# A two-layer fused transformer kernel: TensorE runs products without use in three known pauses

## The chip, the cores and the metric
The kernel runs on one NeuronCore of a Trainium2 chip. TensorE multiplies, VectorE (DVE), ScalarE (ACT) and GpSimd (POOL) do the rest, SyncE (SP) starts most DMA transfers. Each engine works through its own instructions in order and waits for the others by semaphores. The metric is the time of one execution on the device in microseconds (us).

## What is computed
Eight images and eight texts make eight sequences of 36 + 128 = 164 tokens of width 192, which go through two layers. Cut to what matters:

```python
h = tokens(x)                                   # norm of the image, 1x1 conv, patches @ proj_w.T + pos
h = concatenate([h, txt], axis=1)               # (8, 164, 192)
h = h + attn0(layernorm(h))                     # 12 heads of 16, softmax
h = h + ffn0(layernorm(h))                      # 16 experts of 512, top 2, and a shared part of 1024
h = h + attn1(layernorm(h))                     # 12 heads of 64, causal
h = h + ffn1(layernorm(h))                      # 8 experts of 192, top 2, and a shared part of 768
# each ffn: routed = sum over the two chosen experts of gate * (silu(x@w1) * (x@w3)) @ w2
#           shared = (silu(x@sw1) * (x@sw3)) @ sw2
```

## The kernel before
The program is written per engine, the order of each engine by hand. The 1312 rows of h stay in SBUF as H, in 16 tiles of 82 rows, two for each sequence.
TensorE goes through: the tokens (sums for the norm, patches by weights, transposes back at line 516); attention0, where each period of a hand-written schedule brings one more sequence in; the first half of the shared part of layer 0 (shared), in which products for the routing table are mixed; experts(0), the routed part; the second half of shared; then the same for layer 1 with attention(1).

Two places have a pause of TensorE by their dependences. Behind the tokens, DVE adds the token products to the position part (add_tokens, line 1376, four calls, semaphore tk_done), takes the statistics of the first sequence, GpSimd makes the inverse root, DVE makes xn (line 1553), and only then TensorE transposes xn (turn_x, line 779), ACT copies it to xT (line 1184), and the projections to q and k start; DVE copies them to kT and qT (line 1605).

In front of each routed part, rows of the normed input are gathered in the order of the experts, 128 a tile. DVE makes the table (rows_of, semaphore rows) while TensorE still works on the shared part, then adds the finished shared part to H (lines 1828 and 1825, semaphore d_used), and only then copies the first two columns of the table (line 1895); GpSimd issues the gathers by them (fetch, line 2009), and they land in xs. TensorE transposes a tile (turn, line 983), ACT copies it to xsT, TensorE multiplies by the expert's two matrices (up) and, one tile later, by the third (down); ACT copies the result to ys and GpSimd scatters it to DRAM (store, line 2016). The order on TensorE is turn 0, turn 1, up 0, turn 2, up 1, down 0, turn 3, up 2, down 1, and so on. fetch(j) waits for the transposes of tile j - 2, and on GpSimd's queue fetches and stores alternate, each with a small addition ahead of it (carry_waits, line 2002).

PSUM bank 7 holds token transposes at first, k and the logits in attention0, and the sums of the routing table in the shared part; in a routed part nothing uses it.

Of the kernel before, what the change touches and what calls it, by code (L numbers as in the profile page):

```python
# [32 lines left out]
P = N // 2  # L33
# [3 lines left out]
G = 3  # L37
# [73 lines left out]
MADE = 17  # L111
# [18 lines left out]
def build(nc, a, out):  # L130
    L = [layer_shapes(0), layer_shapes(1)]
    with ExitStack() as ctx:
        def sb(name, shape, dt=F32):
            return ctx.enter_context(nc.sbuf_tensor(name, shape, dt))

        def sem(name):
            return ctx.enter_context(nc.semaphore(name))

        ps = ctx.enter_context(nc.psum_tensor("ps", [128, 8, 512], F32))  # L140
# [10 lines left out]
        ident_b = sb("ident_b", [P, P], BF16)  # L151
        mask_b = sb("mask_b", [P, G, P], BF16)
# [131 lines left out]
        const_made = sem("const_made")  # L284
# [204 lines left out]
        def _(pe):  # L489
            def mm(o, l, r, start=True, stop=True):  # L490
                return nc.tensor.matmul(o, l, r, start=start, stop=stop, skip_group_check=True)  # L491

            pe.wait_ge(const_made, 1)
            pe.wait_ge(tk_sum, 1)
# [479 lines left out]
            def experts(i):  # L975
                c, m = L[i], S[i]

                def turn(j, u, k, first):
                    pe.wait_ge((m.xs0, m.xs1)[u], 16 * (k + 1))
                    if not first:  # L980
                        pe.wait_ge(m.xsT_made, j)
                    for n in range(2):
                        x_ = nc.tensor.transpose(ps[0:KC, 0, n * SLOTS:(n + 1) * SLOTS], xs[u][:, n * KC:(n + 1) * KC], ident)  # L983
                    x_.then_inc(m.xs_T, 1)

                def up(j, u, k, first):
                    pe.wait_ge(m.xsT_made, j + 1)
                    if not first:
                        pe.wait_ge(m.hg_made, j - 1)
                    for w in range(2):  # L990
                        pe.wait_ge(((m.w1_0, m.w1_1), (m.w3_0, m.w3_1))[w][u], 16 * (k + 1))
                        for n in range(c.nch):
                            for q in range(2):
                                x_ = mm(ps[0:c.mc, 1 + 2 * w + u, n * SLOTS:(n + 1) * SLOTS], w13[i][u][w][:, q, n * c.mc:(n + 1) * c.mc],
                                        xsT[u][:, q, :], q == 0, q == 1)
                        x_.then_inc((m.gate_full, m.h_full)[w], 1)

                def down(j, u, k, first):
                    pe.wait_ge((m.w2_0, m.w2_1)[u], 16 * (k + 1))
                    pe.wait_ge(m.hg_made, j + 1)  # L1000
                    if not first:
                        pe.wait_ge(m.y_copied, j - 1)
                    for n in range(c.nch):
                        x_ = mm(ps[:, 5 + u, 0:D], hg[u][0:c.mc, n, :], w2[u][0:c.mc, n, :], n == 0, n == c.nch - 1)
                    x_.then_inc(m.y_full, 1)

                def two_tiles(k, first):

                    turn(2 * k, 0, k, False)
                    up(2 * k - 1, 1, k - 1, first)  # L1010
                    down(2 * k - 2, 0, k - 1, first)
                    turn(2 * k + 1, 1, k, False)
                    up(2 * k, 0, k, False)
                    down(2 * k - 1, 1, k - 1, first)

                pairs = pe.value_load(more_pairs[i][:, :], min_val=c.least_pairs - 2, max_val=c.nt // 2 - 2) + 2
                pe.wait_ge(m.gu_used, BEFORE * c.sch)
                pe.wait_ge(m.d_used, 4 * BEFORE)
                turn(0, 0, 0, True)
                turn(1, 1, 0, False)  # L1020
                up(0, 0, 0, True)
                two_tiles(1, True)
                with pe.Fori(2, pairs) as k:
                    two_tiles(k, False)
                up(2 * pairs - 1, 1, pairs - 1, False)
                down(2 * pairs - 2, 0, pairs - 1, False)
                down(2 * pairs - 1, 1, pairs - 1, False)
                pe.wait_ge(m.y_copied, 2 * pairs)

            pe.wait_ge(tk_done, 4)  # L1030
            for i in range(2):
                if i == 0:
                    attention0()
                else:
                    images()
                shared(i, 0, None)
                pe.wait_ge(S[i].tile_ids, 2)
                experts(i)
                if i == 0:
                    turn_x, images = attention(1)  # L1040
                    shared(0, 1, turn_x)
                else:
                    shared(1, 1, None)
# [1135 lines left out]
```

## Time and profile before

| | us |
|---|---|
| median of three runs | 916.04 |
| the three runs | 910.83, 916.04, 916.3 |
| the profiled execution | 908.7 |
| its span, first to last instruction | 906.9 |
| mean granted clock of TensorE, share of full | 0.954 |
| TensorE busy, matmul / weight load | 833.2 / 741.7 |
| DVE busy | 432.8 |
| ACT busy | 272.6 |
| POOL busy | 207.1 |

The span is what the rows count in; 1.8 us of the execution lie around it. TensorE is busy for 92% of the span, but a busy record of a matmul runs from its start to a modelled end, and is as long as the clock is slow. The granted clock is that of TensorE as the chip's records have it: 1.00 is 2.4 GHz and 0.50 is 1.2 GHz, so a value between says how much of a stretch was spent at each.

### The profile page before, as it was taken

What the parts mean: (1) busy time and instruction counts of PE and PEld (TensorE: products, weight loads), DVE (VectorE), ACT (ScalarE), POOL (GpSimd) and SP (SyncE); (2) the same over time, 40 slices, a digit from 0 to 9 for tenths busy, and PEclk for the clock granted to TensorE, in tenths of its full rate; (3) what the DMA queues carried; (4) which work ended last, traced back from release to release, by engine and by line L of the source; (5) the groups of instructions that cost most, each with busy time, mean ns of one, the idle gap of its engine ahead of it and who ended that gap; (6) DMA issues with size and microseconds to landing.
All of it is one profiled execution on the core that took longest, in us unless ns stands there. A gap on an engine that the chain in (4) does not pass through costs nothing.

```text
span 906.9 us, 18809 instructions
## 1 busy us (share of the span) xinstructions
PE 833.2 (92%) x6618; PEld 741.7 (82%) x6618; DVE 432.8 (48%) x1100; ACT 272.6 (30%) x846; POOL 207.1 (23%) x369
## 2 busy tenths in 40 slices
PE   3789898779979999999989999999999989799998
PEld 2767776569979999999968888878878879788897
DVE  6668887447511111114553656656655526412134
ACT  2023333333212222221121533533532533133310
POOL 0112322310034444420000012012013010268610
PEclk9989999779989999999987999999999979899999
DMA  6300000024159999952020000000000000167651
GB/s 185 105 1 1 13 8 7 12 62 121 28 147 267 274 268 272 271 148 58 21 59 1 7 1 7 6 0 6 6 0 6 7 7 27 44 184 220 187 115 38
DMA packets 37691, 72.43 MB, mean 80 GB/s; under 512 B 5876, under 2 KB 25345, under 8 KB 37348
## 3 DMA queue, kind: packets, MB, share of 16 engines
q1 hardware_dynamic: 25924, 46.91, 19.4%
q10 hardware_dynamic: 6720, 14.55, 5.5%
q0 software_dynamic: 4992, 10.23, 4.0%
q8 instruction: 35, 0.57, 0.3%
q14 instruction: 20, 0.16, 0.1%
HBM read 63.54 MB, written 8.13 MB: 79 GB/s over the span
## 4 chain that ended last, share of the span: by engine, by line
PE 79%; DVE 8%; issue 5%; DMA 3%; POOL 2%; ACT 2%; POOLq 0%; ACTq 0%; DVEq 0%
PE ps L491 74%; DVE qT L1594 3%; PE ps L620 3%; DVE ET L1566 2%; DMA xs<-normal_rows,from_row 2%; POOL xs L2009 1%; PE ps L983 1%; POOL carrier L2002 1%; ACT OT L1105 0%; DMA w<-in_xp 0%; DVE xn L1589 0%; ACT w L1055 0%; POOL expert_out L2016 0%; PE ps L656 0%; PE ps L779 0%
## 5 line engine op out<-in xcount | busy, mean ns | idle before, releaser
L491 PE MATMUL ps<-xsT,w 96*128 96x128 f32 (+1 forms) x1280 | 156.9, 281 | 0.0
L491 PEld LDWEIGHTS ps<-xsT,w 96*128 96x128 f32 (+1 forms) x1280 | 151.8, 189 | 0.3
L1879 DVE TENSOR_TENSOR hg<-sg,ps 128x512 f32<-128x512 f32 (+1 forms) x52 | 29.3, 563 | 173.8 <-PE ps L491 151.6
L491 PE MATMUL ps<-xT,wqk 96*128 96x164 f32 (+1 forms) x576 | 91.1, 316 | 1.3 <-ACT xT L1184 1.3
L491 PEld LDWEIGHTS ps<-xT,wqk 96*128 96x128 f32 (+1 forms) x576 | 86.9, 199 | 6.2 <-issue 5.4
L491 PE MATMUL ps<-wd,gT 128*82 128x192 f32 x448 | 81.6, 327 | 0.0
L2009 POOL DMA_INDIRECT xs<-normal_rows,from_row x52 | 50.9, 978 | 97.0 <-DVE from_row L1895 87.4
L491 PE MATMUL ps<-kT,qT 32*82 32x164 f32 (+2 forms) x768 | 71.0, 293 | 2.1 <-ACT Ex L1197 1.3
L1076 ACT ACTIVATE Ex<-ps,nb 82x82 f32<-82x82 f32 (+1 forms) x192 | 66.4, 360 | 18.1 <-DVE nb L1440 17.6
L491 PEld LDWEIGHTS ps<-wd,gT 128*82 128x82 f32 x448 | 68.1, 152 | 4.1
L491 PE MATMUL ps<-ET,V 82*64 82x82 f32 (+1 forms) x384 | 64.2, 296 | 3.6 <-ACT OT L1105 3.6
L1438 DVE TENSOR_REDUCE top<-ps 82x3 f32<-82x246 f32 x64 | 34.0, 531 | 63.0 <-PE ps L491 63.0
L1236 ACT ACTIVATE sg<-ps 128x328 f32<-128x328 f32 x56 | 24.8, 443 | 127.8 <-PE ps L491 127.8
L491 PEld LDWEIGHTS ps<-kT,qT 32*82 32x82 f32 (+1 forms) x768 | 58.8, 152 | 5.1 <-issue 3.5
L491 PEld LDWEIGHTS ps<-ET,V 82*64 82x64 f32 x384 | 47.6, 145 | 18.0 <-issue 6.4
L491 PE MATMUL ps<-w,hg 128*128 128x192 f32 (+1 forms) x320 | 61.2, 329 | 0.7 <-DMA w<-in_we_down 0.7
L1959 POOL TENSOR_TENSOR ve<-mv,eps 82x2 f32<-82x2 f32 x16 | 3.1, 192 | 253.3 <-DVE mv L1470 180.6
L1808 DVE TENSOR_TENSOR gT<-sg,ps 128x328 f32<-128x328 f32 x56 | 27.6, 492 | 65.7 <-ACT sg L1236 65.6
L491 PE MATMUL ps<-wo,OT 128*82 128x192 f32 x288 | 56.4, 356 | 1.3 <-ACT OT L1105 0.7
L2016 POOL DMA_INDIRECT expert_out<-ys,to_row x52 | 51.9, 998 | 21.2 <-issue 19.5
L491 PE MATMUL ps<-wv,xT 96*82 96x384 f32 (+1 forms) x192 | 56.2, 442 | 0.0
L491 PEld LDWEIGHTS ps<-wo,OT 128*82 128x82 f32 x288 | 47.3, 168 | 8.1 <-issue 2.8
(216 smaller groups left out, 1403.2 us busy)
## 6 DMA issues: line engine op xcount, KB each, us to landing
w<-in_we_gate SPq DMA_DIRECT2D x28, 384.0 KB, 4.7
w<-in_we_up SPq DMA_DIRECT2D x28, 384.0 KB, 4.9
w<-in_we_down ACTq DMA_DIRECT2D x28, 384.0 KB, 4.1
w<-in_we_gate SPq DMA_DIRECT2D x24, 144.0 KB
w<-in_we_up SPq DMA_DIRECT2D x24, 144.0 KB
w<-in_we_down ACTq DMA_DIRECT2D x24, 144.0 KB
normal_rows<-xn SPq DMA_DIRECT2D x16, 120.0 KB
XN<-expert_out SPq DMA_DIRECT2D x4, 480.0 KB
```

The costliest lines, as they stand in the source:

```text
L491: return nc.tensor.matmul(o, l, r, start=start, stop=stop, skip_group_check=True)
L620: x_ = nc.tensor.transpose(bank[:, at:at + P], Ex[g % 2][:, s, n, kc * P:(kc + 1) * P], ident[0:P, 0:P])
L983: x_ = nc.tensor.transpose(ps[0:KC, 0, n * SLOTS:(n + 1) * SLOTS], xs[u][:, n * KC:(n + 1) * KC], ident)
L1076: x_ = nc.scalar.activation(Ex[g % 2][:, s, n, 0:kl], ps[0:P, RING + j % 4, n * kl:(n + 1) * kl], ACT.Exp, bias=nb[:, (2 * g + s) % 4, n:n ...
L1236: nc.scalar.activation(sg[u][:, 0:2 * N], ps[:, u, 0:2 * N], ACT.Silu).then_inc(S[i].silu, 1)
L1438: nc.vector.tensor_reduce(top[:, r, :], ps[0:P, RING + j % 4, 0:G * kl].rearrange("p (h k) -> p h k", h=G), AX.X, ALU.max).then_inc(m.nbc, 1)
L1566: x_ = nc.vector.tensor_reduce(tops[:, s, 64 * j:64 * j + 64].rearrange("p (g r) -> p g r", g=2)[:, :, 16:16 + G], ps[0:P, QUAD + 2 * j:QU ...
L1594: nc.vector.reciprocal(O_rec, ps[:, PS_X, 0:3 * N].rearrange("p (k n) -> p k n", k=3)).then_inc(m.rsc, 1)
L1808: nc.vector.tensor_tensor(gT[:, job % 4, :], sg[u][:, 0:2 * N], ps[:, 2 + u, 0:2 * N], ALU.mult).then_inc(m.gu_used, 1)
L1879: nc.vector.tensor_tensor(hg[u][0:c.mc, 0:c.nch, :], sg[u][0:c.mc, 0:w].rearrange("p (c n) -> p c n", c=c.nch), ps[0:c.mc, 3 + u, 0:w].rea ...
L2009: nc.gpsimd.indirect_dma_start(out=xs[u][:, :], out_offset=None, in_=Xd[i], in_offset=bass.IndirectOffsetOnAxis(ap=from_row[u][:, 0:1], ax ...
L2016: nc.gpsimd.indirect_dma_start(out=Ys[i], out_offset=bass.IndirectOffsetOnAxis(ap=to_row[u][:, 0:1], axis=0), in_=ys[u][:, :], in_offset=N ...
```

## The change
A new function idle_products(n) issues n products of the bf16 identity (ident_b, 82 x 82) by the bf16 causal mask (mask_b, 82 x 246) into bank 7 of PSUM, where nobody reads them. It is called three times on TensorE: 24 products behind the tokens, once the fourth add_tokens is done (tk_done) and the constants exist (const_made); and 32 in front of each of the two routed parts, once the shared part is added (d_used) and the routing table made (rows, which frees bank 7). No semaphore is set by them, and no other engine's instructions change.

```diff
@@ -491,6 +491,11 @@
                 return nc.tensor.matmul(o, l, r, start=start, stop=stop, skip_group_check=True)
 
 
+            def idle_products(n):
+
+                for _ in range(n):
+                    mm(ps[0:P, 7, 0:G * P], ident_b[:, :], mask_b[:, :, :])
+
@@ -1016,6 +1021,8 @@
                 pe.wait_ge(m.gu_used, BEFORE * c.sch)
                 pe.wait_ge(m.d_used, 4 * BEFORE)
+                pe.wait_ge(m.rows, 2)
+                idle_products(32)
                 turn(0, 0, 0, True)
                 turn(1, 1, 0, False)
                 up(0, 0, 0, True)
@@ -1028,6 +1035,8 @@
                 pe.wait_ge(m.y_copied, 2 * pairs)
 
             pe.wait_ge(tk_done, 4)
+            pe.wait_ge(const_made, MADE)
+            idle_products(24)
             for i in range(2):
```

TensorE's instructions from the token transposes (line 516 before, 521 after) to the first scores, before:

```order
L516 MATMUL ps<-consts,kT 36x96 x16
L779 MATMUL ps<-consts,xn 96x82 x4
L491 MATMUL ps<-xT,wqk 128x164 x12
L491 MATMUL ps<-kT,qT 82x164 x12
L491 MATMUL ps<-wv,xT 82x192 x4
```

and with the change:

```order
L521 MATMUL ps<-consts,kT 36x96 x16
L491 MATMUL ps<-mask_b,ident_b 82x246 x24
L784 MATMUL ps<-consts,xn 96x82 x4
L491 MATMUL ps<-xT,wqk 128x164 x12
L491 MATMUL ps<-kT,qT 82x164 x12
L491 MATMUL ps<-wv,xT 82x192 x4
```

The 24 products stand between the two groups of transposes; what follows keeps its order.

TensorE at the start of the first routed part, from the last products of the shared part (wd, gT) to the first expert products (xsT, w), before:

```order
L491 MATMUL ps<-wd,gT 82x192 x12
L1016 TENSOR_LOAD more_pairs
L1016 ISA x2
L983 MATMUL ps<-consts,xs 96x128 x4
L491 MATMUL ps<-xsT,w_0 128x128 x16
```

and with the change:

```order
L491 MATMUL ps<-wd,gT 82x192 x12
L1021 TENSOR_LOAD more_pairs
L1021 ISA x2
L491 MATMUL ps<-mask_b,ident_b 82x246 x32
L988 MATMUL ps<-consts,xs 96x128 x4
L491 MATMUL ps<-xsT,w_0 128x128 x16
```

The 32 products stand in front of the transposes of the first two tiles. In layer 1 it is the same, with 8 expert products a tile instead of 16.

## Rows read from the trace of the kernel before
**Rows 1.** The page: shares of the chain that ended last; costliest group of instructions.
```profile
PE 79%; DVE 8%; issue 5%; DMA 3%; POOL 2%; ACT 2%; POOLq 0%; ACTq 0%; DVEq 0%
...
L491 PE MATMUL ps<-xsT,w 96*128 96x128 f32 (+1 forms) x1280 | 156.9, 281 | 0.0
```
**Rows 2.** Stretches: length, busy (x) PE, PEld, DVE, ACT, POOL, clock, DMA share, GB/s.
```profile
254.00:262.00 8.00, 7.49 (x40) 7.48 (x41) 0.56 (x2) 1.30 (x4) 2.23 (x4) 0.57 0.27 74
468.00:492.00 24.00, 23.19 (x108) 19.99 (x109) 9.28 (x26) 7.72 (x40) 0.88 (x2) 0.57 0.00 1
...
786.00:794.00 8.00, 6.95 (x36) 6.69 (x37) 0.79 (x4) 1.84 (x5) 3.46 (x6) 0.57 0.29 75
...
804.00:808.00 4.00, 4.00 (x23) 3.86 (x22) 0.64 (x3) 0.57 (x2) 1.40 (x4) 0.62 0.39 109
```
**Rows 3.** Timeline from the tokens to the projections: start, duration, instructions, idle before.
```profile
27.84 1.45 DVE L1376 TENSOR_TENSOR H<-ps,cmat 36x384 f32<-36x384 f32 x3
...
30.14 0.46 PE L779 MATMUL ps<-consts,xn 82*96 82x82 f32 x4 [2.75 <-DVE xn L1553]
...
31.27 5.26 PE L491 MATMUL ps<-xT,wqk 96*128 96x164 f32 x24 [0.67 <-ACT xT L1184]
...
40.73 1.95 PE L491 MATMUL ps<-xT,wqk 96*128 96x164 f32 x12 [0.61 <-ACT xT L1184]
```
**Rows 4.** Timeline at the start of the first routed part.
```profile
248.50 1.20 DVE L1828 TENSOR_TENSOR H<-ps,H 82x384 f32<-82x384 f32 x2 [2.35 <-PE ps L491]
...
253.35 0.39 PE L983 MATMUL ps<-consts,xs 128*96 128x128 f32 x2 [4.31 <-DMA xs<-normal_rows,from_row]
...
254.51 0.66 PE L983 MATMUL ps<-consts,xs 128*96 128x128 f32 x2 [0.77 <-DMA xs<-normal_rows,from_row]
254.54 0.97 POOL L2009 DMA_INDIRECT xs<-normal_rows,from_row  x1 [0.45 <-issue]
...
254.97 6.59 PE L491 MATMUL ps<-xsT,w 96*128 96x128 f32 x32
261.39 0.39 PE L983 MATMUL ps<-consts,xs 128*96 128x128 f32 x2
261.61 3.74 PE L491 MATMUL ps<-xsT,w 96*128 96x128 f32 x32
265.19 1.47 PE L491 MATMUL ps<-w,hg 128*128 128x192 f32 x8
```
**Rows 5.** Timeline around the start of the second routed part.
```profile
778.51 1.21 PE L491 MATMUL ps<-V,XN 82*128 82x72 bf16 x32
...
781.74 1.39 DVE L1825 SCALAR_TENSOR_TENSOR H<-ps,alpha,H 82x192 f32<-82x192 f32 x4 [0.57 <-PE ps L491]
...
783.48 1.05 POOL L2009 DMA_INDIRECT xs<-normal_rows,from_row  x1 [36.52 <-DVE from_row L1895]
...
786.34 0.40 PE L983 MATMUL ps<-consts,xs 128*96 128x128 f32 x2 [3.98 <-DMA xs<-normal_rows,from_row]
...
787.54 0.97 POOL L2009 DMA_INDIRECT xs<-normal_rows,from_row  x1 [0.46 <-issue]
...
787.91 3.62 PE L491 MATMUL ps<-xsT,w 96*96 96x128 f32 x16
791.32 0.63 PE L983 MATMUL ps<-consts,xs 128*96 128x128 f32 x2
...
794.31 0.82 PE L491 MATMUL ps<-w,hg 96*128 96x192 f32 x4
794.97 0.38 PE L983 MATMUL ps<-consts,xs 128*96 128x128 f32 x2
...
797.71 0.97 POOL L2009 DMA_INDIRECT xs<-normal_rows,from_row  x1 [0.15 <-issue]
...
801.95 0.42 PE L983 MATMUL ps<-consts,xs 128*96 128x128 f32 x2 [1.58 <-DMA xs<-normal_rows,from_row]
```
**Rows 6.** Timeline of TensorE at the start of the attention of layer 1.
```profile
468.81 0.77 PE L620 MATMUL ps<-consts,Ex 82*82 82x82 f32 x6 [2.06 <-DVE Ex L1451]
```

## Prediction
> **What bounds the kernel now.** I read the chain that ended last first: TensorE holds 79% of it [rows 1]. Next come the granted clock in stretches [rows 2], and the timeline around each of the three pauses [rows 3 to 6]. The engine is on the path nearly everywhere, so what counts is how fast it runs. Mostly the clock is at full, 2.4 GHz, but after pauses it falls to half, 1.2 GHz: two of the stretches shown begin right behind the pauses in front of the routed parts [rows 2]. A row that reads 0.57 over 8 us holds some 6.9 us at half clock. The reader should see that the engine is called busy in them (7.49 of 8.00 us): the loss is not idle time but products that last twice as long.
>
> **Price of one product without use.** It is bf16, 82 rows by 246 columns. The nearest row is the bf16 run of 32 products of 72 columns in 1.21 us [rows 5], 38 ns each, of which 72 columns at 2.4 GHz are 30; 8 ns are left over. So 246 / 2.4 + 8 = 110 ns: 24 take 2.65 us and 32 take 3.5 us. At half clock it is 246 / 1.2 + 8 = 213 ns: 5.1 us and 6.8 us.
> The Trainium skill (TensorE: Matmul & The Clock Gate, section Back-to-back issue gap) gives N / 2.4 + 2.5 ns for an isolated gap, 105 ns here; 32 would then take 3.36 us, and the sum below would gain 0.15 us. No row here has a stream of this shape.
>
> **Pause 1, behind the tokens.** TensorE's first transpose of xn starts at 30.14 after 2.75 us idle [rows 3]. The products wait for the fourth add_tokens, which ends at 27.84 + 1.45 = 29.29; the other semaphore, const_made, is long past its count then. Start 29.4, end 29.4 + 2.65 = 32.05. TensorE works in order, so the transposes of xn, ready at 30.14, stand behind them: a delay of 1.9 us, and nothing hides it, since the copy of xT, the 24 product records and the copy of qT follow one from the other [rows 3]. In return the clock should hold. The 24 records take 5.26 us today; 12 of the same take 1.95 later [rows 3], of which 0.16 is the overlap with the next (as 261.61 + 3.74 against 265.19 in [rows 4]), so at full clock 24 take 2 x 1.95 - 0.16 = 3.74. At half clock all through it would be 7.5, so the clock fell on the way. Gain 5.26 - 3.74 = 1.5. **Pause 1: +0.4 us**, a shade slower. Its bounds: the gain can be up to 2.3 (the transposes too would have been at half clock, had it fallen earlier), so -0.4; or the clock falls before or during the products, since 2.0 us without work still stand ahead of them and a pause of that length ahead of 468.81 was followed by a long stretch at half clock [rows 2, 6]. Then the products take up to 5.1 us, the delay is 4.4, and with no gain it is +4.4. I take +0.4, since in this trace the clock fell only after the records had begun.
>
> **Pause 2, in front of the first routed part.** The last wait that gates the products is the add of the shared part, which ends at 248.50 + 1.20 = 249.70 [rows 4]; the row table is made before that. Start 249.8, end 253.3. The first transpose of gathered rows starts at 253.35 today, released by its gather: the products are hidden by that gather, to 0.05 us. Were they at half clock, they would end at 256.6 and cost 3.3. What they should buy: from 254.51 on the second transposes and the first tile's 32 records last until 261.39, 6.88 us; at full clock the same is 0.22 (261.39 to 261.61) and 3.58 (261.61 to 265.19) [rows 4]. Gain 6.88 - 3.80 = 3.1 us. Is something else late next? The third tile's gather is issued at 254.54 and the first one took 2.86 us from issue to the transpose (783.48 to 786.34, [rows 5]), so it is there at 257.4, before 258.3, when TensorE now wants it. The weights are loaded two tiles ahead, and TensorE shows 0.0 us of idle time in front of its products of gathered rows [rows 1], so the lead is kept. **Pause 2: -3.1 us**; bounds 0 (the clock falls all the same) and -3.5.
>
> **Pause 3, in front of the second routed part.** The four adds end at 781.74 + 1.39 = 783.13 [rows 5]. Start 783.25, end 786.75; the first transpose starts at 786.34 today, so it is 0.4 us late. The next gather (787.54) stands behind that transpose and becomes 787.95; its rows are there at 790.8. The first tile's 16 records take 3.41 until the next transpose; at full clock they take half of 32 such, 1.8, and end near 789.8, so TensorE then waits for the gather until 790.8. The transposes that stood at 791.32 are only 0.5 earlier. Another 0.2 + 1.8 + 0.65 (transposes, the second tile, its 4 down records) bring the first down-product's end to 793.4; today it is 794.97. That is 1.5 us, and it is what counts, for the way on leads through GpSimd: copy of y, store, then the gather at 797.71, for which TensorE stands still until 801.95 [rows 5]. **Pause 3: -1.5 us**; bounds +0.4 and -3.0. The last holds if the second stretch at half clock, in 804 to 808, goes too: 4 us at 0.62 [rows 2] are up to 3 us at half clock, that is some 1.5 us lost by the clock.
>
> **Sum.** 0.4 - 3.1 - 1.5 = -4.2 us. Against the profiled execution, 908.7 - 4.2 = 904.5. That execution is the fastest of four: the three timed ones are 910.83, 916.04 and 916.3. I start from the middle between their median, 916.04, and the mean of all four, 912.97, that is 914.5, and forecast 914.5 - 4.2 = 910.3. Added instructions are otherwise covered: no other engine touches bank 7 of PSUM then, and nothing waits for the products.
>
> **Rivals.**
> (a) The clock isn't held: products on an 82-row mask that is mostly zero don't count as work enough, or the pause left ahead of them is enough for the fall. For: the stretch 468 to 492 reads 0.57 with TensorE 23.19 of 24 us busy [rows 2], so a busy engine alone doesn't bring the clock back, and that stretch begins with products of 82 rows [rows 6]. Against: the products here follow each other without a gap. It is one mechanism with its place at 29.4: the 1.9 us delay of pause 1 stays, 0.4 at pause 3 too, no gain: 914.5 + 2.3 = 916.8, and 919.3 if the first 24 run at half clock. This is the slower end; it decides from the granted clock while the 24 records run.
> (b) More is gained: besides the 4.2 us the second stretch of the second routed part goes (1.5), and pause 1 gives 0.4 rather than costing 0.4. 914.5 - 4.2 - 1.5 - 0.8 = 908.0.
> (c) The gain is made and then lost in the scatter of later stretches. The one from 468 to 492 holds an idle time of 2.06 us at its start [rows 6] and is worth up to 24 x 0.43 = 10 us if TensorE bounds it all [rows 2]; whether such a stretch comes, and how long, seems not to be fixed by the program, since the four executions differ by 7.6 us. With the work up to there 2.7 us earlier it may fall otherwise. Middle 914, either way by 5.
> [...]
>
> **How the numbers follow.** Forecast 0.50, (a) 0.15, (b) 0.15, (c) 0.20. The range takes all but the outer ends of (a) and (c): 904 to 918. Faster by over 1% (about what a measurement of this kernel can tell from no change) means under 905.4: some of (b) and the lucky half of (c), 0.14. Slower by over 1% needs (a) with half-clock products and bad luck in (c): 0.03. Within 1%: 0.83.
>
> **What would show it.** Right: granted clock 1.00 from 254 to 262 and from 786 to 794, 32 records of the first tile in 3.7 us instead of 6.6, first transpose of the first routed part not later against the add before it. Pause 1: the first transpose of xn some 1.9 us later, the 24 records behind it in 3.7 us. Wrong: a clock that still reads near 0.57 there; products that take over 0.15 us each; a gather that is late at 258; or a later stretch at half clock that is longer than before by what was gained.

## The result, and the profile after

| | before | with the change |
|---|---|---|
| median of 20 executions, us | 912.24 | 904.11 |
| mean of 20 executions, us | 912.05 | 904.97 |
| lowest to highest, us | 903.52 to 917.67 | 894.87 to 913.56 |

The ratio is 0.9889 with a 95% interval of 0.9861 to 0.9916: 1.1% faster where 0.5% was forecast. The ratio leaves out executions far above the fastest of their kernel, here seven of the change and, by the same rule, one of before; the seven are only executions with more time at half clock, and without them the gain looks larger. The means over all executions differ by 7.1 us, 0.8%, with a 95% interval of 4.1 to 10.1. I use such means over all executions from here on.

The profiled execution of the changed kernel is the slowest of its 20, 913.56 us with a span of 911.7. It shows each step all the same. It is slow because of what comes ahead of the first routed part: the add there ends at 260.79 instead of 249.70, with 51 us at half clock up to there where before has 31. First the granted clock in stretches that answer to [rows 2], 4 to 10 us later by the clock of this trace, with 30 to 32 ahead of them (columns as there):

```profile
30.00:32.00 2.00, 2.00 (x11) 1.89 (x10) 1.23 (x6) 0.00 (x0) 1.02 (x2) 0.50 1.03 258
...
264.00:272.00 8.00, 7.18 (x64) 6.75 (x63) 1.06 (x4) 2.08 (x5) 3.32 (x6) 1.00 0.45 119
476.00:500.00 24.00, 23.16 (x108) 19.94 (x109) 9.42 (x26) 7.91 (x40) 0.88 (x2) 0.57 0.00 1
794.00:802.00 8.00, 5.87 (x51) 5.39 (x49) 1.42 (x7) 1.86 (x5) 3.48 (x6) 1.00 0.34 88
808.00:812.00 4.00, 3.14 (x27) 3.10 (x28) 0.79 (x4) 0.97 (x3) 2.67 (x5) 1.00 0.74 236
```

The three stretches in the routed parts, the one that answers to 804 to 808 of before among them, read 1.00 now. The one of the attention is as it was. Behind the tokens the clock fell while the products ran. The timeline there, which answers to [rows 3]:

```profile
25.86 1.54 PE L521 MATMUL ps<-consts,kT 96*36 96x96 f32 x16
...
27.86 1.45 DVE L1385 TENSOR_TENSOR H<-ps,cmat 36x384 f32<-36x384 f32 x3
...
29.36 4.90 PE L491 MATMUL ps<-mask_b,ident_b 82*82 82x246 bf16 x24 [1.96 <-DVE H L1385]
...
34.06 0.75 PE L784 MATMUL ps<-consts,xn 82*96 82x82 f32 x4
...
35.48 5.75 PE L491 MATMUL ps<-xT,wqk 96*128 96x164 f32 x24 [0.67 <-ACT xT L1193]
```

24 products take 4.90 us, the transposes of xn start at 34.06 instead of 30.14, and the 24 records behind them take 5.75 instead of 5.26. The start of the first routed part, which answers to [rows 4]:

```profile
259.59 1.20 DVE L1837 TENSOR_TENSOR H<-ps,H 82x384 f32<-82x384 f32 x2 [2.35 <-PE ps L491]
...
260.89 3.53 PE L491 MATMUL ps<-mask_b,ident_b 82*82 82x246 bf16 x32 [0.76 <-issue]
...
264.34 0.42 PE L988 MATMUL ps<-consts,xs 128*96 128x128 f32 x2
...
265.58 0.42 PE L988 MATMUL ps<-consts,xs 128*96 128x128 f32 x2 [0.82 <-DMA xs<-normal_rows,from_row]
...
265.84 3.74 PE L491 MATMUL ps<-xsT,w 96*128 96x128 f32 x32
269.42 0.38 PE L988 MATMUL ps<-consts,xs 128*96 128x128 f32 x2
```

From the end of the add (260.79) to the first transpose of gathered rows it is 3.55 us, before it was 3.65: the products are hidden by the gather. From the second transposes to the third it is 3.84 us, before 6.88. And the start of the second routed part, which answers to [rows 5]:

```profile
791.13 3.52 PE L491 MATMUL ps<-mask_b,ident_b 82*82 82x246 bf16 x32 [0.88 <-issue]
794.49 0.38 PE L988 MATMUL ps<-consts,xs 128*96 128x128 f32 x2
795.43 0.39 PE L988 MATMUL ps<-consts,xs 128*96 128x128 f32 x2 [0.55 <-DMA xs<-normal_rows,from_row]
795.66 1.91 PE L491 MATMUL ps<-xsT,w 96*96 96x128 f32 x16
799.15 0.42 PE L988 MATMUL ps<-consts,xs 128*96 128x128 f32 x2 [1.58 <-DMA xs<-normal_rows,from_row]
799.41 1.91 PE L491 MATMUL ps<-xsT,w 96*96 96x128 f32 x16
```

The first tile takes 1.9 us where it took 3.6, and then TensorE waits 1.58 us for the gather, where the forecast had some 1 us. A rest like the one that ends at 801.95 in [rows 5] comes later here, and this time the clock holds behind it (808 to 812 above):

```profile
808.86 0.42 PE L988 MATMUL ps<-consts,xs 128*96 128x128 f32 x2 [1.64 <-DMA xs<-normal_rows,from_row]
```

**A measure for every execution.** Each execution comes with its span and its mean granted clock. Since the clock has two levels, 2 x (1 - clock) x span is the time it spent at half: 82.7 us in the trace of before. Over 81 later executions of before the time follows this number on one line, with a slope of 0.44 us per us and 1.3 us of scatter around it. (Where TensorE bounds everything the slope would be 0.5.) So nearly all the scatter of this kernel, some 10 us either way, is time at half clock, and a kernel is told by two numbers: its mean time at half clock, and its time with 0.45 times that taken off, which is what the clock doesn't explain. The table has all the kernels of the next section; differences are against the executions of before in the same session, with 95% intervals (1.96 standard errors; with 6 executions they should be a little wider, ± 5.9 instead of ± 4.6). The row of before pools three sessions: 85.3, 83.9 and 80.8 us at half clock, rest 872.3, 872.7 and 871.7. The last of them, on another chip of the same kind, is the one of "all three early, again" and "all early and the attention".

| kernel | executions | difference, us | at half clock, us | rest, us |
|---|---|---|---|---|
| before | 81 | | 83.7 | 872.4 |
| the change | 20 | -7.1 ± 3.0 | 63.6 | 876.4 |
| the change again | 12 | -3.8 ± 4.6 | 69.3 | 875.4 |
| behind the tokens only | 12 | +0.4 ± 2.8 | 81.4 | 874.5 |
| both routed parts only | 12 | -6.2 ± 3.9 | 63.0 | 876.2 |
| first routed part only | 12 | -2.4 ± 2.9 | 77.8 | 873.0 |
| second routed part only | 12 | -2.3 ± 2.4 | 73.0 | 875.3 |
| behind the tokens, early | 12 | -3.0 ± 2.1 | 77.3 | 872.9 |
| all three early | 6 | -8.6 ± 4.6 | 58.3 | 875.9 |
| all three early, again | 12 | -5.9 ± 2.9 | 60.5 | 875.0 |
| attention of layer 1 only | 12 | -4.9 ± 2.9 | 74.0 | 872.2 |
| all early and the attention | 6 | -14.3 ± 2.7 | 44.0 | 873.9 |

### The profile page after: what moved, and what is told of

The parts are those of the page before. It is cut to its first block, busy times and chain, and to the rows that moved or that the text cites. A ratio compares the mean times of both kernels' runs of the same rounds, so it can differ in the third digit from the quotient of the medians.

```text
span 911.7 us, 18985 instructions
## 1 busy us (share of the span) xinstructions
PE 842.5 (92%) x6706; PEld 748.6 (82%) x6706; DVE 433.1 (48%) x1100; ACT 272.8 (30%) x846; POOL 207.1 (23%) x369
## 4 chain that ended last, share of the span: by engine, by line
PE 80%; DVE 8%; issue 4%; DMA 4%; ACT 2%; POOL 1%; ACTq 0%; POOLq 0%; DVEq 0%
PE ps L491 75%; DMA xs<-normal_rows,from_row 3%; DVE qT L1603 3%; PE ps L625 3%; DVE ET L1575 2%; PE ps L988 1%; DMA w<-in_xp 0%; ACT OT L1114 0%; DVE xn L1598 0%; ACT w L1064 0%; PE ps L784 0%; POOL carrier L2011 0%; PE ps L661 0%; PE ps L534 0%; ACT ys L1272 0%
## 5 line engine op out<-in xcount | busy, mean ns | idle before, releaser
L491 PE MATMUL ps<-xsT,w 96*128 96x128 f32 (+1 forms) x1280 | 150.7, 274 | 0.0
L491 PEld LDWEIGHTS ps<-xsT,w 96*128 96x128 f32 (+1 forms) x1280 | 145.4, 183 | 0.2
L2025 POOL DMA_INDIRECT expert_out<-ys,to_row x52 | 51.9, 998 | 20.5 <-issue 18.6
```

Source lines behind the costliest of these rows:

```text
L2025: nc.gpsimd.indirect_dma_start(out=Ys[i], out_offset=bass.IndirectOffsetOnAxis(ap=to_row[u][:, 0:1], axis=0), in_=ys[u][:, :], in_offset=N ...
```

## The experiments

**The place behind the tokens alone.** The change without the lines in experts:

```diff
-                pe.wait_ge(m.rows, 2)
-                idle_products(32)
```

> Only the 24 products behind the tokens. Theory A (the gain is all in the routed parts, pause 1 costs what it delays): 0 to 3 us slower than before, ratio 1.000 to 1.003. Theory B (pause 1 shares in the gain, because a clock held there spares half-clock stretches later in the attention of layer 0): 1.5 to 4 us faster, ratio 0.996 to 0.998. In the profile either way the transposes of xn start 1.9 us later if the products run at full clock and up to 4 us later if they run at half.

Measured 0.4 us slower, ratio 1.0012 (0.9978 to 1.0047). Theory A fits; the interval reaches 2.4 us faster, so it does not exclude the lower part of Theory B. The profiled execution was one in which the clock did hold there:

```profile
27.33 1.54 PE L521 MATMUL ps<-consts,kT 96*36 96x96 f32 x16
30.83 2.71 PE L491 MATMUL ps<-mask_b,ident_b 82*82 82x246 bf16 x24 [1.96 <-DVE H L1383]
33.38 0.45 PE L784 MATMUL ps<-consts,xn 82*96 82x82 f32 x4
34.49 3.60 PE L491 MATMUL ps<-xT,wqk 96*128 96x164 f32 x24 [0.67 <-ACT xT L1191]
```

The 24 products take 2.71 us at full clock, 113 ns for each. From the token transposes to those of xn it is 6.05 us, before 25.84 to 30.14 = 4.30: a delay of 1.75. The 24 records take 3.60 instead of 5.26: 1.66 given back. The table agrees: 2.1 us more in the rest, 2.3 us less at half clock. It is the only one of three traces with these late products in which the clock held. In the profiled execution of the change it fell soon after their start, and in that of the change once more it fell on the way:

```profile
29.35 3.48 PE L491 MATMUL ps<-mask_b,ident_b 82*82 82x246 bf16 x24 [1.96 <-DVE H L1385]
32.62 0.75 PE L784 MATMUL ps<-consts,xn 82*96 82x82 f32 x4
34.04 5.51 PE L491 MATMUL ps<-xT,wqk 96*128 96x164 f32 x24 [0.67 <-ACT xT L1193]
```

There the delay is 2.5 us and nothing comes back.

**The routed parts alone.** The change without the products behind the tokens:

```diff
-            pe.wait_ge(const_made, MADE)
-            idle_products(24)
```

> Only the 32 products in front of each routed part. Theory A: the whole gain of the change or more, 8 to 11 us, ratio 0.988 to 0.991. Theory B: 4.6 us (3.1 for the first routed part, 1.5 for the second) to 6, ratio 0.993 to 0.995. In the profile the granted clock is 1.00 through the first two tiles of each routed part.

Measured 6.2 us faster; the ratio is 0.9883 (0.9841 to 0.9924). So these two places alone gain as much as the change, within the intervals. At half clock it is 22 us less, and not the 13.6 that stand at the two starts (6.8 each). But 22 x 0.45 would be 10 us: the rest grew by 3.8. The expected clock of 1.00 through the first tiles is in the trace.

**Behind the tokens, but early.** idle_products takes a bank, and the call goes ahead of the wait for the added tokens; routed parts as before:

```diff
+            pe.wait_ge(const_made, MADE)
+            idle_products(25, 2)
             pe.wait_ge(tk_done, 4)
```

> Only pause 1, but 25 products that start right behind the token transposes (27.4 us) in PSUM bank 2, ahead of the wait for the added tokens, so that they fill the pause and end at 30.1, when the transposes of xn may start. Theory A: the delay of 1.9 us is gone and the clock is held: 1.5 us faster than before, 2 to 4 faster than with the 24 late products alone. Theory B: more, 3 to 5 us faster than before. If the clock falls in spite of it (products don't count as work), no change.

Measured 3.0 us faster, ratio 0.997 (0.9942 to 0.9998), 3.4 us better than the late products. The delay is gone:

```profile
27.86 1.54 PE L521 MATMUL ps<-consts,kT 96*36 96x96 f32 x16
29.24 2.79 PE L491 MATMUL ps<-mask_b,ident_b 82*82 82x246 bf16 x25
32.15 0.46 PE L784 MATMUL ps<-consts,xn 82*96 82x82 f32 x4
33.28 3.60 PE L491 MATMUL ps<-xT,wqk 96*128 96x164 f32 x24 [0.67 <-ACT xT L1191]
```

27.86 to 32.15 are 4.29 us, as before, and the rest in the table is that of before. The products are the same in kind and nearly in number; they start with the pause instead of 1.96 us into it. The traces of all the kernels agree, with much scatter: from the token transposes to the add in front of the first routed part it is 221.1 to 223.7 us in the four with the early products (mean 223.0), 222.9 to 233.5 in the five with none (mean 226.3), and 223.5, 226.3 and 234.9 in the three with the late ones.

**All three places early.** As above, and in experts:

```diff
+                pe.wait_ge(m.rows, 2)
+                idle_products(38 if i == 0 else 36)
                 pe.wait_ge(m.gu_used, BEFORE * c.sch)
                 pe.wait_ge(m.d_used, 4 * BEFORE)
-                pe.wait_ge(m.rows, 2)
-                idle_products(32)
```

> All three pauses filled from their start: 25 products in bank 2 behind the tokens, 38 and 36 ahead of the wait for the added shared part in front of the routed parts. Theory A: the gain of the routed parts plus 1.5 us, some 10 to 12 us faster than before. Theory B: 9 to 11. Either way 2 us or more faster than the change as it is, if what the change loses is the delay at pause 1.

Measured 8.6 us faster with 6 executions. The second time, with 12:

> All pauses but that of the attention, once more for more executions (there were 6): 7 to 10 us faster than before in the mean if the early fill of pause 1 adds to the routed parts; 6 if it does not.

Measured 5.9 us faster, ratio 0.9943 (0.991 to 0.9975). Together 6.8. That is no more than the change itself within the intervals, so that the early fill adds to the routed parts isn't shown by these two; the time at half clock is 3 to 11 us lower than in the two measurements of the change. The traces point at a loss in the second routed part. In all three with the 36 early products there (these two and that of the last experiment) a stretch of 3.4 or 6.8 us at half clock comes later in that part, and in none of the four with the 32 late ones. From the last add to the end of the last expert product these three take 79.9 to 81.0 us, the five traces with no products there 79.2 to 81.4, the four with the late ones 77.5 to 79.7. The early products in that place were not run alone.

**The change once more.** Nothing edited.

> The change as it is, once more, beside its parts. Theory A (the terms of the sum were right and the rest is scatter): 4 to 7 us faster than before in the mean of all executions. Theory B (a term is missing): 8 us or more again. Through the granted clock of every execution: 21 us less at half clock than before (85), each worth 0.44 us, and 2 to 4 us taken back by what is not the clock.

Measured 3.8 us faster, ratio 0.9927 (0.9881 to 0.9973). That lies just under Theory A, and at half clock it is 15 us less than the executions of before beside it, not 21. Weighed by their intervals the two measurements of the change give some 6 us; all 32 executions of the change against all 101 of before give 4.9 ± 2.4. Its profiled execution took 895.6 us of span, 16 less than the first one, of the same program.

**The first routed part alone**, with the two lines in experts under `if i == 0:`.

> Only the 32 products in front of the first routed part. By the sum of the prediction 3.1 us faster than before, with 6.8 us less at half clock. If the DMA limit takes the lead back in some executions (turns of the tiles over 5.09 us apart, DMA share over 1.03), 0 to 3 us, and the profile shows whether.

Measured 2.4 us faster, ratio 0.9969 (0.9929 to 1.0009), which alone is not clear of no change; the trace is. In the profiled execution the third tile's transposes follow the second's after 3.83 us, and from the end of the add to the end of the routed part it is 147.9 us, before 150.9: the 3.0 are kept. Not so in that of both routed parts together. Here are 40 us inside the first routed part of before, of the first routed part alone, and of both (three traces, the columns of [rows 2]):

```profile
300.00:340.00 40.00, 40.00 (x332) 39.71 (x331) 6.87 (x24) 9.63 (x23) 18.46 (x31) 1.00 0.97 271
```
```profile
300.00:340.00 40.00, 40.00 (x332) 39.71 (x331) 6.82 (x24) 10.24 (x24) 18.57 (x32) 1.00 0.97 269
```
```profile
300.00:340.00 40.00, 39.30 (x320) 38.27 (x319) 7.21 (x24) 9.46 (x22) 17.96 (x31) 1.00 1.04 261
```

In the last one the DMA engines are busier and move less, 261 GB/s for 271, TensorE is no longer busy all the time, and its transposes wait for gathered rows:

```profile
307.90 0.42 PE L988 MATMUL ps<-consts,xs 128*96 128x128 f32 x2
313.67 0.42 PE L988 MATMUL ps<-consts,xs 128*96 128x128 f32 x2 [0.48 <-DMA xs<-normal_rows,from_row]
318.96 0.38 PE L988 MATMUL ps<-consts,xs 128*96 128x128 f32 x2
```

Two tiles lie 5.77 us apart where 5.09 is the usual distance. The routed part takes 151.0 us there, as with the cold start. Over the profiled executions: the five without products in this place took 150.9 to 151.0; of the seven with them, four took 147.8 or 147.9, and three 150.1, 150.8 and 151.0. Whether the early start brings the transfers into trouble or whether these had slower transfers anyway isn't settled; none of the five others had such tiles.

**The second routed part alone**, with the two lines under `if i == 1:`.

> Only the 32 products in front of the second routed part. By the sum of the prediction 1.5 us faster, with 6.8 us less at half clock. If holding the clock there also spares the later stretches at half clock (in 804 to 808 and behind the end of the routed part, 865 to 869), 13 to 14 us less at half clock and 3 to 5 us faster.

Measured 2.3 us faster, ratio 0.9986 (0.995 to 1.0022), again not clear of no change alone, with 11 us less at half clock, not 6.8: the later stretches go as well. 804 to 808 in its trace:

```profile
804.00:808.00 4.00, 4.00 (x34) 3.75 (x32) 1.00 (x5) 1.62 (x5) 3.47 (x6) 1.00 0.62 172
```

[rows 2] has 0.62 there for the clock. The expected 3 to 5 us don't come, though: the rest grows by 2.9. Over the traces this routed part takes 80.3 to 81.4 us with 10.2 us at half clock in it, 79.2 and 79.4 with 6.8, and 77.5 to 79.7 with none: some 0.2 us for one at half clock, and not 0.44. TensorE waits for gathers in it at full clock too (the 1.58 and 1.64 us above), and time at half clock costs little where it waits anyway. That GpSimd's chain of gathers and stores is what sets the pace fits this, but no run tests it.

**The attention of layer 1 alone.** No products in the three places, and 18 behind the transposes of the second sequence:

```diff
                         turn_x(b + 1)
+                        idle_products(18, 6)
```

> None of the three places; instead 18 products in PSUM bank 6 in the pause of 2 us at the start of the attention of layer 1, behind the transposes of the second sequence. If that short pause makes the stretch of 20.5 us at half clock, it goes: 20 us less at half clock and 8 to 9 us faster. If the products of that stage are themselves too thin to keep the clock, the stretch only starts a little later and nothing is gained (0 to 1 us).

Measured 4.9 us faster, ratio 0.9945 (0.9907 to 0.9983), with 10 us less at half clock. In the profiled execution the stretch of [rows 2] is gone, and the first transposes behind the fill start as soon after those of xn as before (2.50 us):

```profile
476.00:500.00 24.00, 23.84 (x171) 19.66 (x170) 15.03 (x38) 10.70 (x55) 0.88 (x2) 1.00 0.00 1
```

TensorE has 171 matmuls in these 24 us, 18 of them without use, and not 108. Whether the stretch comes is not fixed by the pause alone: of the ten profiled executions without this fill nine have it. In the tenth, that of the change again, the same pause of 2 us stood unfilled and the clock held; the time from the first routed part to the adds of the second was 374.5 us there instead of 382.5. So the gain is some 8 us in the executions that would have had it, and the mean is less. Part of the stretch seems to move: the next one in the trace, 10.2 us long in eight of the nine traces that have the stretch of the attention, is 13.7 us in the three that don't.

**All early, and the attention.** The two edits together.

> The three pauses filled from their start (25, 38 and 36 products) and the 18 products at the start of the attention of layer 1. Parts measured alone: 2.9 us for the early fill of pause 1, 6.1 for the two routed parts, 5.0 for the attention; if they add up, 13 to 14 us faster than before (mean near 897). If the stretches at half clock only move from one place to another, no better than all_early, some 8 us. Either way the times of single executions should lie on one line over their time at half clock, with a slope near 0.44 us per us.

Measured 14.3 us faster than before: 893.37 us in the median of 6 executions, 890.97 to 896.14, beside 906.94 for before; ratio 0.9867 (0.9819 to 0.9914). The parts measured alone add up to 3.0 + 6.2 + 4.9 = 14.1, though the 6.2 are those of the late products, and with the 6.8 of all three early it would be 11.7; the intervals don't tell the two apart. The six times lie too close together to test the slope. It is the fastest of all the kernels here. The clock of its profiled execution in 40 slices has only three that don't read 9:

```profile
PEclk9999999779999999999999999999999979999999
```

## Why the prediction was wrong

It forecast 4.2 us less. The ratio says 1.1%, some 10 us; the means say 7.1 us, and 3.8 the second time. The time itself, 904.11, lies at the low end of the range. The direction was right, and so was the mechanism in front of the routed parts; the size was not. By its own steps:

**Price of a product.** 110 ns at full clock and 213 at half were forecast; 113 and, with the clock at half for nearly all of them, 204 were measured (2.71 and 4.90 us for 24), and 32 take 3.53 us where 3.5 were forecast. The working behind it was not right, though. From 25 products (2.79 us) to 32 (3.53) it is 0.74 us for seven more, some 105 ns each, and about 0.16 us come once, with the last one. The 105 ns by the formula of the Trainium skill (TensorE: Matmul & The Clock Gate, section Back-to-back issue gap) are this spacing, so the trace agrees with it; the 8 ns that the prediction added to every product stand in for a tail that each run of products has once.

**Pause 1, +0.4 us.** Measured +0.4 ± 2.8 for this place alone, and in its trace the two parts are as named: 1.75 us of delay (1.9 forecast), 1.66 given back (1.5 forecast). That the number agrees is partly luck. The case feared in its bounds, that the clock falls before or during the products, came in the two other traces with them: it cost 3.9 and 2.5 us of delay and gave nothing back (the 24 records take 5.75 and 5.51 us, before 5.26). "I take +0.4, since in this trace the clock fell only after the records had begun" was one trace's evidence.

**Pause 2, -3.1 us.** 6.88 us became 3.84, a gain of 3.04, and the place alone measured -2.4 ± 2.9. The products were hidden by the gather as forecast. "So the lead is kept" failed in part: in three of seven profiled executions late gathers took between 2.2 us and all of it back. The page of before shows no idle time in front of the products of gathered rows [rows 1], but that the DMA engines were some 97% busy at the same time was the row to ask.

**Pause 3, -1.5 us.** In time the term holds: the place alone measured -2.3 ± 2.4, and the traces with the late products are some 1.5 us shorter in this part, on average, than those with none. In time at half clock it was mis-sized: 11 us less, where the stretch right behind the pause is 6.8. The forecast left the one in 804 to 808 to the bounds. The four profiled executions with the late products have no time at half clock in the second routed part; the five with none have 10.2, 10.2, 10.2, 6.8 and 6.8 us.

**The sum, and the step that failed.** Here the prediction went wrong, as far as the runs show it: it took off only the stretch at half clock right behind each pause and put the rest of the kernel at no change. That is 6.8 us twice, and 3 us for the 1.5 us gained at pause 1. The 32 executions of the change have 18 us less at half clock than before, the 20 of the first measurement 20 less, and the 12 with the routed parts alone 22 less where the forecast had 13.6. The 4 us beyond the forecast at pause 3 account for part of it. How much time that makes is not shown: at 0.45 each it would be 2 us, at the 0.2 of this routed part 1 us, and the rest grew by 3 to 4 us, which wasn't forecast either. In it are the delay of pause 1, the gathers that came late, and that time at half clock costs less than half where TensorE waits anyway. The three places measured alone add up to 0.4 - 2.4 - 2.3 = -4.3 ± 4.7, which is the forecast; what carries the total to -7.1 stays open. Some of it is chance: the 20 executions of before beside the change have a mean 2 us above that of the 81 later ones.

**The start, 914.5.** It was 2 to 4 us too high: 81 executions of before have a mean of 910.0, the 20 beside the change 912.05. The prediction saw the scatter and its cause in (c), but did not draw the conclusion that one trace gives one drawing of where the clock falls. The two profiled executions of the one changed program differ by 16 us.

**The rivals.** (a) is excluded in the routed parts: in every profiled execution with the products the clock is at full through the first tiles behind them. Behind the tokens its second half came true, in two of three traces: the pause left ahead of the products was enough for the fall. That it is the pause and not the kind of products is shown by the early ones, the same products without the pause, behind which the 24 records take 3.60 us in all four traces. (b) is half right: with the late products the second stretch of the second routed part is gone in all four traces, but it is missing in two of the five without them as well, and pause 1 did not give 0.4. (c) is the scatter that both measurements of the change have, ± 3 and ± 4.6 us. That a rest of 2 us can bring the clock down is shown by the attention: nine of ten traces with 2.06 us of rest have a stretch of 17 to 20.5 us at half clock behind it, and neither of the two with the rest filled has one. It need not: the tenth trace held, and so did the clock behind the 1.64 us in the second routed part.

**What stays open.** Why three of seven executions with an early lead had slow transfers. Why in two of five traces of kernels that run no products in the second routed part its second stretch at half clock is missing. And how much of the 7.1 us is chance: two measurements give 7.1 ± 3.0 and 3.8 ± 4.6, all executions together 4.9 ± 2.4, and the forecast of 4.2 lies in all three.

## What to carry to other kernels

Before a change of the clock is costed, add up the time at half clock over the whole trace, not only behind the pause that is filled, and do it for several executions: 2 x (1 - clock) x span times 0.44 explained this kernel's scatter to 1.3 us. Behind the tokens the products held the clock in every trace when they started with the pause; with 2 us of it left open in front they did so in one of three, and the place alone measured +0.4 ± 2.8 us instead of -3.0 ± 2.1. It is no rule for every place: in front of the second routed part the late products did better in the traces than the early ones. A pause far from any obvious stall can be the dear one: 2 us in the attention cost 8 us in the traces and 4 us in front of the first routed part cost 3, since the clock stayed at half for 20.5 us behind the one and for 6.8 us behind the other.

## What the runs showed of the hardware that was not expected

At half clock the engine can be busy for a long time without getting back to full: 23.19 of 24 us busy in [rows 2] with the attention's products of 82 rows, and 20.5 of the 24 us at half clock, while behind the pauses of the routed parts it was back within 7 us. In the traces where the clock did not fall, the same products of the attention ran at 1.00 throughout. The pause in front of them was 2.06 us, and it had this effect in nine of ten profiled executions.
